# Attention on one core: the order of two subtractions and the value products in TensorE's program

## The diff under test

In each step the value products are issued ahead of `o_rest` and `v_rest`; the first half of the output projection stays ahead of the value products. The instructions and their waits are the same.

```diff
                             if t == SLOT_OF[kind] and kind != WO:
                                 bank_read(kind, g, hg, b, last)
                                 issue(kind, g, hg, b, chunk_at(b, hg, kind, last)[1])
+                        if t == SLOT_OF[WO] - 1:
+                            bank_read(WO, g, hg, b, last)
+                            pe.wait_ge(otl, 2 * g + 2)
+                            if g == 0:
+                                pe.wait_ge(wol, 1)
+                            out_project((hg + NG - 1) % NG, 0, wo_bank)
+                        values(n, j, g)
                         for c in range(2):
                             if t == SLOT_OF[OT0 + c] + 1:
                                 o_rest(g, c, chunk_at(b, hg, OT0 + c, last)[1])
                         if not (last and hg == NG - 1):
                             for c in range(2):
                                 if t == SLOT_OF[(V01, V23)[c]] + 1:
                                     v_rest(g + 1, c, (hg + 1) % 2, chunk_at(b, hg, (V01, V23)[c], last)[1])
-                        if t == SLOT_OF[WO] - 1:
-                            bank_read(WO, g, hg, b, last)
-                            pe.wait_ge(otl, 2 * g + 2)
-                            if g == 0:
-                                pe.wait_ge(wol, 1)
-                            out_project((hg + NG - 1) % NG, 0, wo_bank)
-                        values(n, j, g)
```

## The program it belongs to

```python
q = x @ Wq + bq
kv = x @ Wkv + bkv
k, v = jnp.split(kv, [H * DQK], axis=-1)
q, k = _rope(heads(q)), _rope(heads(k))
scores = jnp.einsum('bhqd,bhkd->bhqk', q, k) * (1.0 / np.sqrt(DQK))
scores = jnp.where(causal[None, None], scores, -jnp.inf)
probs = jax.nn.softmax(scores, axis=-1)
out = jnp.einsum('bhqk,bhkd->bhqd', probs, v)
return out.transpose(0, 2, 1, 3).reshape(b, s, H * DV) @ Wo + bo
```

## Baseline

| | |
|---|---|
| time, median of 3 runs | 965.23 us (964.38 to 965.41) |
| profiled execution: its time, its span | 964.06 us, 961.7 us |
| TensorE (PE) busy | 867.1 us, 90% of the span |
| VectorE (DVE) busy | 752.0 us, 78% |
| ScalarE (ACT) busy | 753.2 us, 78% |
| GpSimd (POOL) busy | 759.5 us, 79% |
| granted TensorE clock, mean | 0.984 |

### Profiler output for the unedited kernel

The page is one execution under the profiler, slowest core; times in us unless marked ns, Lnnn a source line. Parts: engine busy times, 40 slices in busy tenths (PEclk is TensorE's granted clock), DMA queues, the critical chain, the costliest instruction groups (busy, mean ns, idle before and its releaser), DMA issues. The chain is left out here.

```text
span 961.7 us, 26010 instructions
## 1 busy us (share of the span) xinstructions
PE 867.1 (90%) x8761; PEld 649.9 (68%) x8761; DVE 752.0 (78%) x2079; ACT 753.2 (78%) x1990; POOL 759.5 (79%) x464
## 2 busy tenths in 40 slices
PE   3699999999999999999999999999996689999995
PEld 1366767766676667676667666676664567788884
DVE  4788888888888888888888788888886687666663
ACT  3689998999899999899989999989885456544442
POOL 3599889988988998899799889988899087255554
PEclk9799999999999999999999999999999799999998
DMA  8333433344343334343333333343373223223330
GB/s 278 67 67 68 99 84 87 82 112 92 76 98 76 75 88 114 88 91 73 94 67 68 89 74 80 79 100 85 88 225 147 66 67 105 72 39 42 46 44 7
DMA packets 75152, 84.06 MB, mean 87 GB/s; under 512 B 13456, under 2 KB 61584, under 8 KB 74768
## 3 DMA queue, kind: packets, MB, share of 16 engines
q1 hardware_dynamic: 68384, 78.19, 33.3%
q0 software_dynamic: 6640, 4.22, 3.2%
HBM read 18.43 MB, written 11.70 MB: 31 GB/s over the span
## 5 line engine op out<-in xcount | busy, mean ns | idle before, releaser
L571 ACT ACTIVATE probs<-masked,negmax 128x128 f32<-128x128 f32 (+3 forms) x512 | 291.3, 575 | 56.7 <-DVE negmax L746 56.2
L754 DVE TENSOR_TENSOR pt_lo<-ps_pt,pt_hi 128x384 f16<-128x384 f32 (+1 forms) x384 | 230.0, 599 | 100.1 <-ACT pt_hi L580 96.2
L746 DVE CUSTOM_DVE_ANT_0 masked<-ps_s,causal,exp_down 128x128 f32<-128x128 f32 (+3 forms) x512 | 268.1, 542 | 9.1 <-PE ps_s L1001 6.9
L1024 PEld LDWEIGHTS ps_o<-v_parts,pt_hi 128*128 128x128 f16 x2560 | 142.1, 98 | 98.9 <-DVE pt_lo L754 44.2
L1001 PE MATMUL ps_s<-stack 128*128 128x128 f16 (+3 forms) x1024 | 203.1, 301 | 5.8 <-DMA stack<-halves 5.5
L580 ACT CAST pt_hi<-ps_pt 128x384 f16<-128x384 f32 (+1 forms) x384 | 197.6, 514 | 8.5 <-PE ps_pt L1010 8.2
L1010 PE MATMUL ps_pt<-ident,probs 128*128 128x128 f32 x1280 | 203.5, 273 | 0.4 <-ACT probs L571 0.4
L1010 PEld LDWEIGHTS ps_pt<-ident,probs 128*128 128x128 f32 x1280 | 158.3, 141 | 41.0 <-ACT probs L571 7.4
L432 POOL TENSOR_TENSOR rot<-prod 128x1024 f32<-128x1024 f32 x62 | 146.5, 2362 | 43.3 <-issue 40.9
L1024 PE MATMUL ps_o<-v_parts,pt_hi 128*128 128x64 f16 x2560 | 164.2, 193 | 17.4 <-DVE pt_lo L754 15.0
L417 POOL TENSOR_TENSOR prod<-k_half,rope 128x1024 f32<-128x1024 f32 x64 | 149.8, 2362 | 21.5 <-ACT k_half L544 12.1
(11 more groups left out here) (191 smaller groups left out, 1922.7 us busy)
## 6 DMA issues: line engine op xcount, KB each, us to landing
stack<-halves SPq DMA_DIRECT2D x512, 96.0 KB, 2.2
we_raw<-w_experts_dram SPq DMA_DIRECT2D x8, 768.0 KB, 7.3
routed<-zero_row SPq DMA_DIRECT2D x13, 193.5 KB, 2.8
rows<-routed SPq DMA_DIRECT2D x39, 64.5 KB, 1.8
xn<-xn_t SPq DMA_DIRECT2D x9, 256.0 KB, 2.7
xt_all<-xt SPq DMA_DIRECT2D x9, 256.0 KB, 2.7
rope<-rope_dram SPq DMA_DIRECT2D x1, 2048.0 KB, 9.6
xt_raw<-xt_all SPq DMA_DIRECT2D x8, 256.0 KB, 3.0
```

What stands on the lines that cost most here:

```text
L571: last = nc.scalar.activation(probs[u][:, cols], masked[u][:, cols], ACT.Exp, bias=negmax[:, par, i, h:h + 1], scale=-1.0, accum_out=rowsu ...
L746: last = nc.vector.tensor_tensor_reduce(out=masked[u][:, cols], in0=ps_s[:, j % 2, cols], in1=causal[:, SEQ - P * (i + 1):], scale=exp_dow ...
L754: nc.vector.tensor_tensor(pt_lo[u][:, :, :].rearrange("p k q -> p (k q)"), ps_pt[:, j % 2, 0:len(UNITS[u]) * P], pt_hi[u][:, :, :].rearran ...
L1024: last = nc.tensor.matmul(out, pt[:, blk, :], v_parts[:, par, v, k, h * DHEAD:(h + 1) * DHEAD], start=(k == 0 and pt is pt_hi[u] and v == ...
```

## Forecast, written ahead of the run

The prediction took attention as a loop over TensorE, ScalarE and VectorE that no single engine bounds. It added 16 x 0.45 = 7 us at the heads' outputs and nothing for V to 965.2 us: 972 us, range 960 to 980 us.

## Timing with the edit

Change in run time: +1.6%.

The kernel became slower: 979.65 us median of 4 runs (979.06 to 983.35) against 965.32 us for the kernel before, now with a fourth run. The ratio is 1.0155, 95% interval 1.0136 to 1.0173, so 13 to 17 us. The profiled execution has a span of 977.2 us, 15.5 us more than before, at a granted clock of 0.981 (0.984 before).

A forecast was written before the change was run, and what follows sets the result against it.

The forecast's parts named there:

- Filling TensorE's gap at V: At V's subtraction, value products fill 0.36 us of TensorE's 0.46 us wait; up to 11 us over 31 groups, counted as nothing.
- ScalarE would stand still about 0.45 us at the heads' outputs: At the heads' outputs, the first subtraction starts 1.0 us later behind the value products, so ScalarE idles about 0.45 us.
- The loss would count in half of the groups: In groups with layer norm or residual work on VectorE, 0.45 us counts fully, 7 us; elsewhere TensorE may hide it.
- The other side, TensorE's order as the pace of most groups: If TensorE sets the loop, V's 0.36 us counts in all 31 groups: 11 us less, 954 us; chance of faster 0.2.

## Afterwards

### Why the prediction was right in its cause and wrong in its size

The main cause: one of the four moved matmuls, the subtraction for the first half of the heads' outputs at step 2, now stands behind value products that wait for VectorE, and ScalarE stands still 0.33 us for it in every head group, so that all of its work behind comes 0.44 us later. With that move alone the kernel took 979.55 us; with the other three alone 966.41 us; with that move and ScalarE's next copy (the second half's high part) drawn into the wait 965.53 us, against 965.0 us before. That same reordering of ScalarE alone left the time where it was (ratio 0.9992, interval 0.9979 to 1.0005).

- **Filling TensorE's gap at V was counted as nothing: right, but for a little.** With V's two subtractions alone behind the value products, TensorE's 10.1 us of waits there (in the stretch from 200 to 700 us) went, its waits for VectorE rose from 7.7 to 12.0 us, and the kernel took 966.72 us, 0.15% more than before (interval 0.01 to 0.28%). The prediction left out the other side of this move, that ScalarE gets V's remainder later. The trace shows ScalarE waiting 0.2 us for it in one group of four, and 0.11 us more between the third and the fourth group, some 0.9 us over 8 batches, which lies within that interval.
- **ScalarE would stand still about 0.45 us at the heads' outputs: right as a delay.** The predicted times themselves (the subtraction ends at 418.17, ScalarE had read the remainder at 417.77) give 0.40 us. Measured, the remainder's copy starts 0.79 us behind the instruction ahead of it, 0.35 us before the change: 0.44 us later. Of that 0.33 us show as idle time; the other 0.11 us are the overlap of the two bars, which goes with the wait (before, the copy started at 417.77, and the bar ahead of it ended at 417.88). Three groups of a batch grew by 0.43 to 0.45 us, and the third by 0.54, of which 0.11 are V's.
- **The loss would count in half of the groups, 16 x 0.45 = 7 us, as TensorE would take the loop over in the others: this step failed.** All four groups of a batch grew by 0.43, 0.45, 0.54 and 0.44 us, 14.9 us over 8 batches, against 14.3 us between the medians. With 32 groups in place of 16 the same sum would have given 14.4 us, that is 979.6 us; how close this comes is partly luck, since the predicted times themselves give 0.40 us a group, 12.8 us in all, and V's 0.9 us is not in the sum. TensorE's busy share of 90% makes it plausible that it sets the pace somewhere in each batch, but the traces show no group where it hid the stand-still. In the fourth group ScalarE's instructions, from the delayed copy to the stand-still of the next group, start at the same distances from that copy as before the change, to within 0.03 us: nothing is made up. In the third group, one of the two supposed to hide it, ScalarE had few waits to spend: from 439 us of the kernel before, over 22 us, it waited 0.85 and 0.70 us for VectorE's row maxima and 0.23 us for TensorE, and after the change all three were there again with the same lengths. Those on whom it waits had fallen back as far as it had.
- **The other side, TensorE's order as the pace of most groups and 954 us, did not happen.** With V's gap filled alone the kernel was 0.15% slower, not faster.

TensorE did not take the loop over: right behind the delayed copy it waits itself for another ScalarE copy. These are two of its waits in the kernel before, 200 to 700 us (total us, times, longest us):

```profile
PE ps_m L1039 <- ACT ot_hi L586: 3.5, 12, 0.3
PE ps_m L905 <- ACT ot_lo L592: 1.7, 11, 0.2
```

The first, 0.29 us for the second half's high part, stands in the first and fourth group of each batch; the second, 0.15 us for a remainder, stands in the second and third: one wait in each of the 23 groups. After the change both are there in as many groups, 0.24 and 0.16 us long. The matmul that waits starts at the same distance behind the delayed copy as before: 1.13 us in the fourth group, and 2.69 us, before 2.70, in the third. So the delay goes on to TensorE almost at once, in every group.

The Trainium skill, "PSUM — Partial Sum Buffer", section "Engine vs sequencer instructions", says that ScalarE's queue is strictly first in, first out and that matmuls start in program order. The traces agree on both: the subtraction had its input at 423.67 us and began at 425.50, behind products that waited, and ScalarE idled 0.33 us although its next copy, whose input TensorE had finished by 424.67 (424.01 + 0.66), could have run. With that copy put first, the idle time was gone.

### What to carry to other kernels

Here a matmul whose result another engine was about to read was better issued ahead of work that still waited, even though another gap looked larger: TensorE's gap was 0.46 us at V and worth nothing, ScalarE's was 0.33 us and cost 14 us. It depends on the reader: the subtraction for the second half of the heads' outputs went behind the value products too, and ScalarE did not wait for it. Whether the delay counted was settled by the waits that the delayed engine had left there, and by whether the engine that was to take over waited for it in its turn, not by that engine's busy share. Where a producer must come late, it is worth looking first for an instruction of the waiting engine that is ready and can go ahead of it.

### What was not expected

TensorE, 90% busy over the span, hid the stand-still of an engine that is 78% busy in none of the four groups of a batch. And a stall on ScalarE cost more than the idle time that the profile shows for it, 0.43 us for 0.33, since the two ScalarE instructions there overlapped by 0.11 us in the timeline before and that overlap goes with the wait.
